# Two token groups' shared expert moved behind the routed blocks in the second FFN

## The chip, the core and the metric

One core of a Trainium2 chip runs the whole program. The metric is device time in microseconds (us); the kernel before takes 670.16 us (median of 3 runs, 668.26 to 670.74). One execution was profiled. It took 667.51 us, of which 665.6 us lie between its first and its last instruction (the span).

## The reference

A "macaron" block on 2048 tokens of width 512: half an FFN, one attention, half an FFN, each with a layer norm before it and a residual sum behind it.

```
x = x + 0.5 * ffn(layernorm(x))
x = x + attention(layernorm(x))      # 4 sequences of 512, one head of 128
x = x + 0.5 * ffn(layernorm(x))

def ffn(x):                          # 16 routed experts, 2 per token, one shared expert
    scores = softmax(x @ router_w + router_b) + router_bias
    keep the 2 best of 4 groups of experts, then the 2 best experts in them
    y = sum over the 2 chosen: score * ((silu(x@w1+b1) * (x@w2+b2)) @ w3 + b3)
    z = silu(x@sw1+sb1) * (x@sw2+sb2) @ sw3 + sb3
    return y + z
```

Both FFNs use the same weights.

## The kernel before

The 2048 tokens are 16 tiles of 128, in four groups of four tiles. Every engine has its own instruction list, written out by hand; the lists meet at semaphores, and each list runs strictly in its written order. So the order of the calls at the end of each engine's block is the schedule.

Values are kept as a high and a low fp16 part, and a product is three fp16 matmuls (high x high, high x low, low x high; `product`, L637 to L642).

An FFN has two parts. The **shared part** of a group g (`shared_part`, one function of that name in each of the lists of GpSimd, ScalarE and TensorE) has four gate-up steps m = 0 to 3 on TensorE, 12 matmuls of 512 columns each (L641), and then a down part, L724 to L731, for four tiles. Steps 0 and 1 give the first 128 inner columns (f = 0), steps 2 and 3 the second (f = 1). Between them stands a chain over three engines for each f: ScalarE takes silu (L494) of the even step and adds the bias of the odd one (L500), GpSimd multiplies the two (L358), ScalarE rounds the product to its high part (L486), GpSimd subtracts to get the low part (L360), and only then can TensorE run the down matmuls of that f. ScalarE copies each tile's result out of PSUM (L518), two buffers deep, and GpSimd adds it to `x` (L369).

The **routed part** starts with logits for each tile: the normalized tile is transposed on TensorE (L650), copied by ScalarE as the high part (L471, which also stores the tile to DRAM, L470), reduced to the low part by VectorE (L974), and multiplied with the router's weights (L663, L668; `router`). `fill` issues one tile's transposes and then the router of the tile before. VectorE then chooses experts (`route_choose`, L1105 on), with one `exp` on ScalarE in its middle (`router_exp`, L564); counts and running counts per expert come from TensorE (`prefix`, L748 to L752); VectorE turns them into slots (`route_slots`, L1153 to L1188), TensorE into a table (`table`, L762), VectorE into gather and scatter indices (`route_index`, L1195 to L1212). Then 47 **blocks** of 128 rows of one expert each: GpSimd gathers the rows from DRAM (L376), four in flight; TensorE transposes (L856), gate-up (L872 to L879), down (L894 and L641 again); VectorE copies the result into one of four output buffers `yo` (L1238), which lie in `xT[2]`, the memory that held group 2's transposed tokens; GpSimd scatters it to DRAM (L382).

At the end each tile's two results are loaded back from DRAM by SyncE's queue (`load_results`, L313), once all scatters have landed, and VectorE adds them to `x` with their gates, two instructions a tile (`combine`, L964 and L966). ScalarE's queue stores the tile to the output (L625).

In the second FFN (index l = 1) the shared groups come in the order 1, 3, 2, 0 (`TURN[1]`). `BEFORE[1]` = 3 says that three of them stand before the blocks, and group 0 behind them. The last group's four tiles ("f1", 3) are transposed beside the gate-up steps of group 1 (`last_rows`). `prefix` stands between gate-up and down of group 3, `table` behind the third gate-up step of group 2.

`u` in the code counts shared parts over both FFNs (u = 4 to 7 in the second). Group 1, the first of the second FFN, is called group 1 below, and so on.

## Time and profile before

| | value |
|---|---|
| runs, median (lowest to highest) | 670.16 us (668.26 to 670.74) |
| profiled execution, its time | 667.51 us |
| its span, first to last instruction | 665.6 us |
| TensorE busy, share of the span | 553.4 us, 83% |
| VectorE busy | 479.8 us, 72% |
| GpSimd busy | 322.7 us, 48% |
| ScalarE busy | 229.7 us, 35% |
| mean granted TensorE clock | 0.943 |
| chain that ended last | PE 58%, DVE 26%, issue 6% |

The shares are means over stages that have different limits: TensorE is full for long stretches in the blocks, and does nothing in the last 19 us. The chain that ended last, followed back from the final instruction, goes through VectorE's `combine` to the last scatter, through all 47 blocks on TensorE, and ahead of them through the choice of experts on VectorE. In the traces PE is TensorE, DVE is VectorE, ACT is ScalarE, POOL is GpSimd and SP is SyncE.

### The profile page before, as it was taken

How to read it: one execution, taken by the hardware profiler on the slowest of the kernel's cores; microseconds unless marked ns; L12 is line 12 of the kernel's file. 1: busy time of each engine (PE TensorE's matmuls, PEld its weight loads, DVE VectorE, ACT ScalarE, POOL GpSimd, SP SyncE). 2: the span in 40 equal slices, each digit the busy share in tenths (PEclk: the TensorE clock that was granted, in tenths of full speed). 3: DMA queues.
4: the chain of work that ended last, by engine and by line, in shares of the span. 5: the costliest groups of instructions: out<-in, count | busy, mean ns of one | idle time of the engine just before them, and what ended most of it. 6: DMA issues, size and time to landing. Idle time of an engine off the chain costs nothing.

```text
span 665.6 us, 11142 instructions
## 1 busy us (share of the span) xinstructions
PE 553.4 (83%) x3716; PEld 368.1 (55%) x3716; DVE 479.8 (72%) x1013; ACT 229.7 (35%) x457; POOL 322.7 (48%) x296
## 2 busy tenths in 40 slices
PE   1586787849999999809779999989979999999970
PEld 1243333327777777505538576544457777777520
DVE  3889899767777777659887653739927777777498
ACT  1335665253333233103515252443332333332120
POOL 0364354566777776402240303035487777776360
PEclk9988997969999999958998999999989999999985
DMA  9875700144454521083300000110036355420099
GB/s 326 308 288 203 299 1 1 46 113 154 147 170 145 179 97 33 2 315 96 95 32 33 33 33 4 61 65 0 1 94 192 135 176 158 153 96 17 17 389 352
DMA packets 35554, 84.15 MB, mean 126 GB/s; under 512 B 8618, under 2 KB 8746, under 8 KB 34352
## 3 DMA queue, kind: packets, MB, share of 16 engines
q0 software_dynamic: 15040, 33.60, 15.9%
q1 hardware_dynamic: 13408, 37.13, 15.4%
q10 hardware_dynamic: 7056, 12.74, 5.0%
q8 instruction: 34, 0.56, 0.4%
q14 instruction: 16, 0.13, 0.1%
HBM read 61.92 MB, written 37.22 MB: 149 GB/s over the span
## 4 chain that ended last, share of the span: by engine, by line
PE 58%; DVE 26%; issue 6%; ACT 3%; DMA 3%; POOL 3%; ACTq 0%; DVEq 0%; POOLq 0%; SPq 0%
PE bank L641 13%; PE bank L875 6%; PE bank L876 6%; PE bank L879 6%; PE bank L856 6%; DVE x L966 4%; DVE w L983 4%; DVE x L964 4%; PE bank L894 3%; DVE st L992 3%; PE bank L775 2%; PE bank L817 2%; PE bank L809 2%; PE bank L782 2%; PE bank L650 2%
## 5 line engine op out<-in xcount | busy, mean ns | idle before, releaser
L382 POOL DMA_INDIRECT y_d<-xT,sidx x94 | 95.1, 1012 | 59.2 <-DVE xT L1238 54.5
L376 POOL DMA_INDIRECT work<-xn_d,gidx x94 | 97.6, 1038 | 32.1 <-issue 26.3
L875 PE MATMUL bank<-w,xT 128*128 x376 | 88.8, 276 | 0.0
L876 PE MATMUL bank<-w,xT 128*128 x376 | 88.7, 276 | 0.0
L569 ACT ACTIVATE xT<-bank 128x128 f32<-128x128 f32 x94 | 26.1, 278 | 169.8 <-PE bank L879 169.8
L351 POOL TENSOR_TENSOR rstd<-veps,mhalf 128x4 f32<-128x4 f32 x12 | 13.4, 1120 | 145.7 <-DVE veps L1001 145.7
L641 PE MATMUL bank<-xT,sw 128*128 128x512 f16 x336 | 79.0, 393 | 4.4 <-ACT shared L494 2.2
L1217 DVE TENSOR_TENSOR xT<-xT,bank 128x128 f32<-128x128 f32 x94 | 27.1, 288 | 76.1 <-ACT xT L569 76.1
L641 PE MATMUL bank<-w,work 128*128 x282 | 76.2, 379 | 0.0
L1229 DVE TENSOR_TENSOR xT<-bank,xT 128x512 f16<-128x512 f32 x94 | 63.9, 681 | 10.4 <-ACT xT L575 10.4
L1238 DVE COPY xT<-bank 128x512 f32<-128x512 f32 x94 | 64.0, 681 | 0.9 <-PE bank L641 0.9
L575 ACT ACTIVATE xT<-bank 128x512 f16<-128x512 f32 x94 | 56.0, 597 | 16.0 <-PE bank L856 16.0
L856 PE MATMUL bank<-keep,work 128*128 128x128 f32 x376 | 57.5, 276 | 4.1 <-DMA work<-xn_d,gidx 3.9
L641 PEld LDWEIGHTS bank<-xT,sw 128*128 128x128 f16 x336 | 32.9, 100 | 44.7 <-issue 7.2
L879 PE MATMUL bank<-w,xT 128*128 x376 | 57.2, 275 | 0.0
L650 PE MATMUL bank<-keep,xn 128*128 128x128 f32 x144 | 24.4, 308 | 34.0 <-DVE xn L1017 33.9
L369 POOL TENSOR_TENSOR x<-x,work 128x512 f32<-128x512 f32 x32 | 42.8, 1349 | 19.0 <-ACT work L518 18.6
L983 DVE SCALAR_TENSOR_TENSOR w<-w 128x512 f16<-128x512 f32 x46 | 42.2, 933 | 8.7 <-ACT w L589 8.3
L856 PEld LDWEIGHTS bank<-keep,work 128*128 128x128 f32 x376 | 44.4, 142 | 6.6 <-DMA work<-xn_d,gidx 4.4
L650 PEld LDWEIGHTS bank<-keep,xn 128*128 128x128 f32 x144 | 19.6, 158 | 46.3 <-DVE xn L1017 25.4
L875 PEld LDWEIGHTS bank<-w,xT 128*128 128x128 f16 x376 | 37.2, 99 | 14.1
L471 ACT ACTIVATE xT<-bank 128x512 f16<-128x512 f32 (+1 forms) x44 | 25.7, 596 | 51.0 <-PE bank L650 49.7
(183 smaller groups left out, 1106.8 us busy)
## 6 DMA issues: line engine op xcount, KB each, us to landing
xT<-y_d SPq DMA_DIRECT2D x16, 512.0 KB, 6.6
w<-w_in SPq DMA_DIRECT2D x7, 1024.0 KB, 6.8
xn_d<-xn ACTq DMA_DIRECT2D x20, 256.0 KB, 2.0
work<-y_d SPq DMA_DIRECT2D x10, 512.0 KB, 7.1
x<-x_in SPq DMA_DIRECT2D x4, 1024.0 KB, 12.7
out<-x ACTq DMA_DIRECT2D x16, 256.0 KB, 5.4
w<-w_in SPq DMA_DIRECT2D x1, 3584.0 KB, 11.7
xn_d<-work ACTq DMA_DIRECT2D x12, 256.0 KB, 2.3
```

What stands on the lines that cost most here:

```text
L376: pool.indirect_dma_start(xg[:, s, :], None, xn_d[l][:, :], bass.IndirectOffsetOnAxis(ap=gidx[:, b:b + 1], axis=0), bounds_check=last_toke ...
L382: pool.indirect_dma_start(y_d[l][:, :], bass.IndirectOffsetOnAxis(ap=sidx[:, b:b + 1], axis=0), yo[:, s, :], None, bounds_check=last_resul ...
L575: nc.scalar.activation(xgT[:, b % AHEAD, :, 0, :], bank[b % 2][:, :].rearrange("p (c n) -> p c n", c=KC), ACT.Copy).then_inc(gTc_s, 1)
L641: ins = pe.matmul(o, lhs(l_part), rhs(r_part), start=start and l_part + r_part == 0, stop=stop and l_part == 1)
L650: ins = pe.transpose(bank[k % 2][:, c * P:(c + 1) * P], xn_slots[XN_AT[LN_AT[kind, g, i]]][:, c * P:(c + 1) * P], ident)
L856: ins = pe.transpose(bank[s][:, c * P:(c + 1) * P], xg[:, r, c * P:(c + 1) * P], ident)
L875: pe.matmul(o, xgT[:, r, c, 0, :], weights(c, 0), start=False, stop=False)
L876: pe.matmul(o, xgT[:, r, c, 0, :], weights(c, 1), start=False, stop=False)
L879: ins = pe.matmul(o, xgT[:, r, c, 1, :], weights(c, 0), start=False, stop=(c == KC - 1))
L983: ve.scalar_tensor_tensor(out=low, in0=w, scalar=WS, in1=high, op0=ALU.mult, op1=ALU.subtract).then_inc(wlo_s, 1)
L1229: ve.tensor_tensor(xgT[:, r, :, 1, :], bank[b % 2][:, :].rearrange("p (c n) -> p c n", c=KC), xgT[:, r, :, 0, :], ALU.subtract).then_inc(g ...
L1238: ve.tensor_copy(yo[:, r, :], bank[6 + b % 2][:, :]).then_inc(yo_s, 1)
```

## The change

In the second FFN only groups 1 and 3 run their shared part ahead of the blocks; groups 2 and 0 run it behind them (`BEFORE[1]` from 3 to 2). Group 2's transposed tokens must live through the blocks for that, so `yo` moves from `xT[2]` into `shared`, the memory of the shared part's activations, for both FFNs. ScalarE's first silu behind the blocks waits until all scatters have read `yo`. The four last tiles are transposed in one row behind the first gate-up step. `router_exp` moves on ScalarE from behind the whole activation chain of group 1 to behind its step m = 1. `prefix` moves to behind the third gate-up step of group 3, `table` to behind all of group 3. GpSimd issues the first four gathers by themselves rather than between group 2's additions. SyncE's queue stores the output between its loads, which use six places rather than eight. The last eight tiles' `combine` each waits for its own addition of z.

```diff
-        yo = ex2[:, :].rearrange("p (s n) -> p s n", s=RING)
+        yo = shared[:, :].rearrange("p (s n) -> p s n", s=RING)
...
-        BEFORE = [G, G - 1]
+        BEFORE = [G, G - 2]
...
-        YIN_AT = [0, 1, 2, 3, 6, 7, 4, 5] + [0, 1, 6, 7] * 2 + [2, 6, 7, 8, 9, 10, 11, 12] * 2
+        LAST = [2, 6, 7, 10, 11, 12]
+        YIN_AT = [0, 1, 2, 3, 6, 7, 4, 5] + [0, 1, 6, 7] * 2 + [LAST[n % len(LAST)] for n in range(NT)]
...
@@ SyncE
-            for l in range(2):
-                for t in range(NT):
-                    load_results(l, t)
+            for t in range(NT):
+                load_results(0, t)
+            for m in range(len(LAST)):
+                load_results(1, m)
+            for m, t in enumerate(TILES[1]):
+                sp.wait_ge(comb_s, NT + m + 1)
+                sp.dma_start(out[t * P:(t + 1) * P, :], x[:, t, :]).then_inc(out_s, 16)
+                if m + len(LAST) < NT:
+                    load_results(1, m + len(LAST))
+            sp.wait_ge(out_s, 16 * NT)
...
@@ GpSimd
-                early = u == l * G + BEFORE[l] - 1
+                early = u == G - 1
...
             for g in TURN[1][:BEFORE[1]]:
                 shared_part(1, g)
+            rows_ready(1)
+            for b in range(RING):
+                gather(1, b)
             experts(1)
...
@@ ScalarE and TensorE
-            last_rows = [[("f1", 3, 0)], [("f1", 3, 1), ("f1", 3, 2)], [("f1", 3, 3)], []]
+            last_rows = [[("f1", 3, i) for i in range(GT)], [], [], []]
...
@@ ScalarE
+                        if m == 0 and u == l * G + BEFORE[l]:
+                            for s in range(RING):
+                                act.wait_ge(put_s[s], ring_base(l + 1, s))
                         nc.scalar.activation(sh_h[:, f, :], bank[3][:, :], ACT.Silu, ...
...
                     for tile in beside[m] if beside else share(beside_gate_up, m):
                         copy_T(*tile)
+                    if l and m == 1 and u == G:
+                        router_exp(l)
                     if m == 2:
                         high_part(0)
...
                 high_part(1)
-                if between:
-                    between(l)
...
-            shared_part(1, 1, beside=last_rows, between=router_exp)
-            for g in TURN[1][1:BEFORE[1]]:
-                shared_part(1, g)
+            shared_part(1, 1, beside=last_rows)
+            shared_part(1, 3)
             experts(1)
             for g in TURN[1][BEFORE[1]:]:
                 shared_part(1, g)
-
-            for m, t in enumerate(TILES[1]):
-                act.wait_ge(comb_s, NT + m + 1)
-                act.dma_start(out[t * P:(t + 1) * P, :], x[:, t, :]).then_inc(out_s, 16)
-            act.wait_ge(out_s, 16 * NT)
...
@@ TensorE
-                        if u == 2 * G - 1 and i == 0:
-                            pe.wait_ge(yo_s, 2 * NB)
+                        if u == l * G + BEFORE[l] and i == 0:
+                            pe.wait_ge(yo_s, (l + 1) * NB)
...
-            shared_part(1, 3, between=prefix)
-            shared_part(1, 2, within=table)
+            shared_part(1, 3, within=prefix)
+            table(1)
             experts(1)
+            shared_part(1, 2)
             shared_part(1, 0)
...
@@ VectorE
-                if n == NT + GT * BEFORE[1]:
-                    ve.wait_ge(zadd_s, 2 * NT)
+                if m >= GT * BEFORE[l]:
+                    ve.wait_ge(zadd_s, n + 1)
```

Three places show what now stands in a row. (The changed file's line numbers are some 7 to 13 higher from the lists on.)

ScalarE, second half of group 1's activation chain. Before (L494 silu, L500 bias, L486 high part, L564 `exp`):

```order
L494 ACTIVATE shared<-bank,keep 128x512 [waits shared_out_done,shared_gate_up_done]
L470 DMA xn_d<-work 128x512 [waits transposed]
L471 ACTIVATE work<-bank 128x4x128
L486 ACTIVATE shared<-shared 128x512 [waits shared_mul_done]
L500 ACTIVATE shared<-bank,keep 128x512 [waits shared_mul_done,shared_gate_up_done]
L486 ACTIVATE shared<-shared 128x512 [waits shared_mul_done]
L564 ACT_TABLE_LOAD
L564 ACTIVATE bank<-bank 128x256 [waits router_exp_in]
```

and after the change (L507 silu, L513 bias, L496 high part, L577 `exp`):

```order
L513 ACTIVATE shared<-bank,keep 128x512 [waits shared_mul_done,shared_gate_up_done]
L577 ACT_TABLE_LOAD
L577 ACTIVATE bank<-bank 128x256 [waits router_exp_in]
L507 ACT_TABLE_LOAD [waits shared_out_done]
L507 ACTIVATE shared<-bank,keep 128x512 [waits shared_gate_up_done]
L496 ACTIVATE shared<-shared 128x512 [waits shared_mul_done]
L513 ACTIVATE shared<-bank,keep 128x512 [waits shared_mul_done,shared_gate_up_done]
L496 ACTIVATE shared<-shared 128x512 [waits shared_mul_done]
```

The `exp`, with its wait for VectorE's logits, now stands ahead of the silu of step 2, both high parts and the bias of step 3 of group 1; its table load and the one for silu behind it moved with it.

TensorE, the way into the blocks. Before, behind the down part of group 3 (L641 gate-up of group 2, L762 `table`):

```order
L731 MATMUL bank<-b,sel_sb 128x512
L641 MATMUL bank<-xT,sw 128x512 [waits shared_act_done,transposed_low_parts]
L641 MATMUL bank<-xT,sw 128x512 x11
L641 MATMUL bank<-xT,sw 128x512 [waits shared_act_done]
L641 MATMUL bank<-xT,sw 128x512 x11
L641 MATMUL bank<-xT,sw 128x512 [waits shared_act_done]
L641 MATMUL bank<-xT,sw 128x512 x11
L762 MATMUL bank<-work 128x48 [waits onehots_ready]
L762 MATMUL bank<-work 128x48 x15
L762 MATMUL bank<-work 128x48 [waits onehots_ready]
L762 MATMUL bank<-work 128x48 x15
L641 MATMUL bank<-xT,sw 128x512 [waits shared_act_done]
```

and after the change (L769 `table`, L863 the first two blocks' transposes, L879 the first block's gate-up):

```order
L738 MATMUL bank<-b,sel_sb 128x512
L769 MATMUL bank<-work 128x48 [waits onehots_ready]
L769 MATMUL bank<-work 128x48 x15
L769 MATMUL bank<-work 128x48 [waits onehots_ready]
L769 MATMUL bank<-work 128x48 x15
L863 MATMUL bank<-keep,work 128x128 [waits gathered0,indices_ready]
L863 MATMUL bank<-keep,work 128x128 x3
L863 MATMUL bank<-keep,work 128x128 [waits gathered1]
L863 MATMUL bank<-keep,work 128x128 x3
L868 TENSOR_LOAD eid [waits expert_numbers_ready]
L879 MATMUL bank<-b,eoh 128x256 [waits block_transposed_copied]
```

Between group 3's down part and the first block nothing is left but `table` and its two waits.

GpSimd, behind the blocks. Before (L382 scatters, L358 product, L360 low part, L369 addition to `x`):

```order
L382 DMA y_d<-xT,sidx 4096x512 [waits block_out_ready] x9
L358 TENSOR_TENSOR shared<-shared 128x512 [waits shared_act_done]
L360 TENSOR_TENSOR shared<-shared 128x512 [waits shared_high_parts]
L358 TENSOR_TENSOR shared<-shared 128x512 [waits shared_act_done]
L360 TENSOR_TENSOR shared<-shared 128x512 [waits shared_high_parts]
L369 TENSOR_TENSOR x<-x,work 128x512 [waits shared_out_copied] x4
```

and after the change (L389, L365, L367, L376):

```order
L389 DMA y_d<-shared,sidx 4096x512 [waits block_out_ready] x9
L365 TENSOR_TENSOR shared<-shared 128x512 [waits shared_act_done]
L367 TENSOR_TENSOR shared<-shared 128x512 [waits shared_high_parts]
L365 TENSOR_TENSOR shared<-shared 128x512 [waits shared_act_done]
L367 TENSOR_TENSOR shared<-shared 128x512 [waits shared_high_parts]
L376 TENSOR_TENSOR x<-x,work 128x512 [waits shared_out_copied] x4
L365 TENSOR_TENSOR shared<-shared 128x512 [waits shared_act_done]
L367 TENSOR_TENSOR shared<-shared 128x512 [waits shared_high_parts]
L365 TENSOR_TENSOR shared<-shared 128x512 [waits shared_act_done]
L367 TENSOR_TENSOR shared<-shared 128x512 [waits shared_high_parts]
L376 TENSOR_TENSOR x<-x,work 128x512 [waits shared_out_copied] x4
```

Two shared groups instead of one stand between the last scatter and the last addition to `x`.

## Rows read from the trace of the kernel before

**Rows 1.** Timeline, PE and DVE, last tiles' logits: start, us, engine, line, [idle before].
```profile
431.09 0.66 PE L650 MATMUL bank<-keep,xn 128*128 128x128 f32 x4 [0.91 <-DVE xn L1017]
432.78 0.69 DVE L974 TENSOR_TENSOR work<-bank,work 128x512 f16<-128x512 f32 x1 [0.38 <-ACT work L471]
442.76 0.18 PE L663 MATMUL bank<-rw,work 128*128 128x32 f16 x1
```
**Rows 2.** Timeline, ACT, group 1 of the second FFN.
```profile
426.44 1.28 ACT L494 ACT_TABLE_LOAD   x1
430.21 0.69 ACT L494 ACTIVATE shared<-bank,keep 128x512 f32<-128x512 f32 x1 [2.48 <-PE bank L641]
...
442.78 0.69 ACT L500 ACTIVATE shared<-bank,keep 128x512 f32<-128x512 f32 x1 [1.30 <-PE bank L641]
444.85 0.63 ACT L486 ACTIVATE shared<-shared 128x512 f16<-128x512 f32 x1 [1.38 <-POOL shared L358]
445.50 1.28 ACT L564 ACT_TABLE_LOAD   x1
446.79 0.37 ACT L564 ACTIVATE bank<-bank 128x256 f32<-128x256 f32 x1
```
**Rows 3.** Timeline, DVE, choice of experts to the indices.
```profile
444.36 0.43 DVE L1110 TENSOR_TENSOR bank<-bank,s 128x256 f32<-128x256 f32 x1
447.19 0.42 DVE L1113 TENSOR_REDUCE s<-bank 128x16 f32<-128x256 f32 x1 [2.40 <-ACT bank L564]
...
461.97 0.42 DVE L1156 TENSOR_TENSOR work<-bank,keep 128x256 f32<-128x256 f32 x1
...
479.18 0.21 DVE L1200 TENSOR_TENSOR gidx<-work 128x48 uint32<-128x48 f32 x1
```
**Rows 4.** Timeline, POOL, group 1's products and additions, first gathers.
```profile
443.55 1.27 POOL L358 TENSOR_TENSOR shared<-shared 128x512 f32<-128x512 f32 x1 [0.84 <-ACT shared L500]
445.56 1.15 POOL L360 TENSOR_TENSOR shared<-shared 128x512 f16<-128x512 f32 x1 [0.74 <-ACT shared L486]
448.08 4.94 POOL L369 TENSOR_TENSOR x<-x,work 128x512 f32<-128x512 f32 x4 [1.37 <-ACT work L518]
...
484.98 1.11 POOL L376 DMA_INDIRECT work<-xn_d,gidx  x1 [0.16 <-issue]
...
487.62 1.02 POOL L376 DMA_INDIRECT work<-xn_d,gidx  x1 [0.16 <-issue]
```
**Rows 5.** Timeline, PE, from group 1's down part to the first block.
```profile
446.77 0.39 PE L727 MATMUL bank<-sw,shared 128*128 128x512 f16 x1 [0.62 <-POOL shared L360]
...
450.44 10.52 PE L641 MATMUL bank<-work,sw 128*128 128x512 f16 x48
461.19 0.56 PE L748 MATMUL bank<-work,ones 128*128 128x16 bf16 x16 [0.22 <-DVE work L1143]
...
491.10 1.07 PE L856 MATMUL bank<-keep,work 128*128 128x128 f32 x4 [1.94 <-DMA work<-xn_d,gidx]
492.16 0.37 PE L872 MATMUL bank<-b,eoh 128*128 128x256 bf16 x1
```
**Rows 6.** Busy time by stretch: us, PE, PEld, DVE, ACT, POOL, PEclk, DMA, GB/s.
```profile
491.00:495.00 4.00, 3.90 (x20) 2.81 (x21) 1.38 (x2) 0.75 (x3) 3.65 (x4) 0.57 0.41 97
```
**Rows 7.** Timeline, PE and SP, behind the blocks.
```profile
626.19 10.52 PE L641 MATMUL bank<-xT,sw 128*128 128x512 f16 x48
...
646.54 0.38 PE L731 MATMUL bank<-b,sel_sb 128*128 128x512 bf16 x1
...
629.95 0.36 SPq L313 DMA_DIRECT2D work<-y_d  x1
```
**Rows 8.** Timeline, POOL and DVE, additions and combine at the end.
```profile
644.88 4.62 POOL L369 TENSOR_TENSOR x<-x,work 128x512 f32<-128x512 f32 x3 [0.39 <-ACT work L518]
...
645.07 1.64 DVE L966 SCALAR_TENSOR_TENSOR x<-work,gates,x 128x512 f32<-128x512 f32 x1
...
662.35 0.75 DVE L966 SCALAR_TENSOR_TENSOR x<-work,gates,x 128x512 f32<-128x512 f32 x1
```

More of the change, by code:

```diff
@@ L142, in macaron_kernel @@
         ex1 = xT[:, 1, :, :].rearrange("p c n -> p (c n)")
-        ex2 = xT[:, 2, :, :].rearrange("p c n -> p (c n)")
         xg = work[:, 2048:4096].rearrange("p (s n) -> p s n", s=RING)
@@ L471, in copy_T, with shared_part @@
                 nc.scalar.activation(dst, bank[k % 2][:, :].rearrange("p (c n) -> p c n", c=KC), ACT.Copy).then_inc(trc_s, 1)
-            last_rows = [[("f1", 3, 0)], [("f1", 3, 1), ("f1", 3, 2)], [("f1", 3, 3)], []]
-            def shared_part(l, g, beside_gate_up=(), beside_down=(), beside=None, between=None):
+            last_rows = [[("f1", 3, i) for i in range(GT)], [], [], []]
+            def shared_part(l, g, beside_gate_up=(), beside_down=(), beside=None):
                 u = SH(l, g)
@@ L682, in flush @@
                     router(*waiting.pop(0))
-            last_rows = [[("f1", 3, 0)], [("f1", 3, 1), ("f1", 3, 2)], [("f1", 3, 3)], []]
+            last_rows = [[("f1", 3, i) for i in range(GT)], [], [], []]
             TABLE_BEHIND = 2
```

## The prediction

> **What bounds the kernel now.** I read the end of the chain of waits first, to see which stages the end hangs on, and then the timeline of each engine in three stretches. From 443 to 479 us the path is VectorE's choice of experts. It starts when the last tile's logits are done, at 442.94 us [rows 1], stops once for ScalarE's `exp` (2.40 us of idle time ahead of 447.19) and ends with the gather indices at 479.39 [rows 3]. TensorE fills this stretch with groups 1, 3 and 2, and `prefix` at 461.19 had waited 0.22 us for VectorE, not the other way round [rows 5]. From 479.39 to 492.16 the path is the way into the blocks: the first gather was issued only at 484.98, behind group 2's products on GpSimd, the second at 487.62, behind an addition [rows 4]; the second block's rows landed at 491.10, and the first block's gate-up began at 492.16 [rows 5]. Then 47 blocks keep TensorE full until 626.19 [rows 7]. I call this moment X. Behind X, group 0's shared part ends on TensorE at 646.92 (X + 20.7) [rows 7], the loads of results start at 629.95, and VectorE's `combine` of 16 tiles ends at 663.10 [rows 8], 2.5 us ahead of the end of the span at 665.6. So the tail is X + 39.4 long, and its end is VectorE's.
>
> **The change, part by part.** It shortens the way into the blocks and lengthens the tail; the rest is to size both.
>
> *Logits.* Now the four last tiles' transposes and routers stand in a row. One tile's way over three engines, transposes to low part, takes from 431.09 to 433.47, 2.4 us [rows 1]. The third tile's transposes stand behind the first tile's router, so two such ways follow one another: 431.09 + 2.4 + 0.2 + 2.4 + 0.2 (routers) = 436.3. Then three gate-up steps stand ahead of the last router (48 matmuls take 10.52 us [rows 5], so 2.6 a step): 436.3 + 7.8 + 0.2 = 444.3, against 442.94. The row of transposes costs 1.4 us.
>
> *The `exp`.* VectorE hands it over 1.85 us behind the last logits (442.94 to 444.79 [rows 1, 3]): 446.15. Its table load, 1.28 us [rows 2], stands on ScalarE right behind the bias of step 1 and is done long before; that a load doesn't wait with its function shows at 426.44, where it ran 2.5 us ahead of the silu that then waited for TensorE [rows 2]. From load's end to VectorE's next step took 447.19 - 446.78 = 0.4, so VectorE goes on at 446.6, 0.6 earlier than before.
>
> *What is queued behind that wait.* ScalarE stands at `exp` from about 440 to 446.5, and behind it stand silu of step 2, both high parts and the bias of step 3; GpSimd's second product and TensorE's down part wait for these. From 446.5: table load 1.28, silu 0.7, high part 0.63 (449.2, the first down matmul may start), bias 0.69, GpSimd's product 1.27, high part 0.63, low part 1.15 [rows 2, 4] with some 0.2 of handing over: 453.2. From the matmul that waited for that low part to the next group's gate-up before took 446.77 to 450.44, 3.7 us [rows 5]. TensorE has then stood from 444.3 to 449.2, nearly 5 us; behind an idle time of 1.94 us at 491 the granted clock was 0.57 of full over 4 us [rows 5, 6], a large part at 1.2 GHz. I add 0.5 for that, since most matmuls in it wait anyway: group 3 starts at 457.4, 7.0 later than at 450.44. With all 26 down matmuls at half speed (0.43 for 0.215 us, from 10.52 / 48) it would be up to 3 more; with none, 0.5 less.
>
> *`prefix`.* It follows three gate-up steps: 457.4 + 7.8 = 465.2, against 461.19. Now it is late for VectorE, whose choice is done at 460.5. The counts take 0.56 [rows 5]; L1156 moves from 461.97 [rows 3] to 465.8, by 3.8, and everything behind it by as much. Group 3's fourth step and down part lie beside VectorE's work. `table`'s second half, behind idle time, may cost 0.4 more at half clock: indices at 479.39 + 4.2 = 483.6.
>
> *Gathers.* They no longer wait for group 2. The second goes out 1.3 us behind the first (1.11 and the gap [rows 4]), at 485.0, and 3.48 later (487.62 to 491.10 [rows 4, 5]) its rows are there: 488.5 against 491.10. **The way into the blocks gains 2.6 us.** The bounds: 0.5 lost if TensorE's half clock lasts as long as above, 3.5 gained with the full clock all through.
>
> *Blocks.* The same 47, the same instructions; `yo` in other memory costs nothing that a row here shows. So X moves to 623.6.
>
> *Tail.* ScalarE's new wait for the scatters ends where the loads start, X + 3.8 [rows 7]; TensorE needs its silu for step 2 only at X + 5.2: nothing, with 1.4 to spare. SyncE now holds a load behind a store; six places instead of eight make the seventh load wait for the first `combine`, some 10 us ahead of its use: nothing. Group 2 takes the place that group 0 had, beside the same first `combine`s: X + 20.7 [rows 7]. Group 0 follows: gate-up 10.4, X + 31.1. Its first addition starts 5.3 later, as group 1's did (442.76 to 448.08 [rows 1, 4], the chain over ScalarE and GpSimd in it), and takes 1.24 (4.94 / 4 [rows 4]): X + 37.7. Twelve tiles are combined by then, at the pace of before. The last four, eight instructions of VectorE, each wait for their own addition. Where both engines run, an addition takes 1.54 (4.62 / 3) and a `combine` instruction 1.64 [rows 8], against 1.24 and 0.75 alone. So three more additions last until X + 42.3; in these 4.6 us VectorE does 2.8 instructions; the other 5.2 take 0.73 each, 3.8: X + 46.1. The last store takes 2.5 as before: **X + 48.6, 9.2 us longer than X + 39.4.**
>
> [...] In the rows an addition and a `combine` instruction share 1.6 us, less than the 2.0 that both take in turn [rows 4, 8]. [...]
>
> [...] The `exp` at 446.79 began 0.01 us behind its load's end [rows 2]. The Trainium skill (ScalarE: Activation LUTs, "What ACT_TABLE_LOAD costs") states about 1.38 us of draining beside a load of 1.28. By it the silu behind `exp`, and so `prefix`, would be 1.4 us later, and the gain 1.2; this trace's row has no such pause.
>
> **Sum.** -2.6 + 9.2 = +6.6 us on the profiled execution's 667.51, 674.1. The median of the runs lies 2.65 above that execution; on 670.16 the forecast is 676.8 us.
>
> **Rivals.**
> *It comes out even.* Group 2 keeps the full clock and runs like group 1 (10.4 and 7.7 for the down part, X + 18.1), group 0 too (X + 36.2), the additions end 2.4 behind (group 1: 450.6 on TensorE, 453.02 on GpSimd [rows 4]), and one `combine` (1.45) and the store follow: X + 42.6, 3.2 longer; less 2.6 is +0.6, 670.8 us. For it: VectorE is idle while group 0 runs, so the contention of group 2 need not return. Against it: before, group 0 in the place of group 2 needed 20.7, and VectorE needs two instructions for each addition.
> *Faster.* `prefix` starts when the choice is done, 460.5, because ScalarE's chain of group 1 hides beside TensorE's work; indices at 478.8, the second gather's rows at 483.7, a gain of 7.4; with the short tail +3.2 that is -4.2, 666.0 us. It decides at the counts: before 461, the gain is there. Against it: the silu of step 2 stands behind `exp` in ScalarE's list, and two gate-up groups can't pass.
> *Much slower.* The half clock lasts through group 1's down part (3 us more) and meets group 0 as it met group 2, whose place took 20.7 instead of 18.1 (2 us more, some of it hidden by VectorE): +10.6, 680.8 us. For it: TensorE now has waits of 5 us at 444 and again ahead of the blocks.
> *The stores don't help.* Moving them to SyncE lets the first leave 15 us earlier, but the end hangs on the last one: no time of its own.
>
> **How the numbers follow.** Forecast 0.65, even 0.17, faster 0.05, much slower 0.13. What can be told from no change is about 0.5%, 3.4 us. Part of the forecast's own spread (half a dozen estimates of 0.5 to 2 us) falls under +3.4: same 0.2, faster 0.05, slower 0.75. The range goes from 669.0 to 683.0: below it lies the faster case and the lower half of the even one, above it the upper edge of much slower.
>
> **What would show it.** In the profile after: last logits near 444.3 and `exp` right behind VectorE; an idle TensorE of nearly 5 us ahead of group 1's down part; counts near 465; the first block's gate-up near 489.5; TensorE's end of the blocks near 623.6; two shared groups behind it, the second's additions beside the last `combine`s; VectorE idle for several us ahead of tile 12. It is wrong if `prefix` waits for VectorE, if the first gate-up of a block comes before 487, or if the last `combine` ends within 42 us of X.

## The result and the profile after

The changed kernel takes 678.12 us (median of 4 runs, 676.32 to 678.84), the kernel before 669.40 beside it: a ratio of 1.0125, with a 95% interval of 1.0095 to 1.0156. That is 8.7 us slower, where 6.6 had been forecast. The profiled execution took 677.73 us, with a span of 675.8.

The two profiled executions are 10.2 us apart. 1.6 of these stand there already at the start of the second FFN: group 1's first gate-up begins at 427.42 us before and at 429.02 after. They are older than any work that the change moves: VectorE's first step on the logits of the first FFN stands at 70.13 and 71.67. So places are counted below from that matmul (the "entry"), and in the tail from X, here the end of the last block's last matmul (0.16 behind the start that stood for it in the prediction). Columns: time before, after, the difference, and the difference that the prediction gave. (The logits count as handed over when VectorE's last step ahead of `exp` ends.)

| from the entry, us | before | after | shift | predicted |
|---|---|---|---|---|
| logits handed to `exp` | 17.37 | 20.00 | +2.6 | +1.4 |
| group 3's gate-up starts | 23.02 | 31.78 | +8.8 | +7.0 |
| experts chosen | 33.71 | 34.65 | +0.9 | -0.6 |
| counts (`prefix`) start | 33.77 | 39.55 | +5.8 | +4.0 |
| indices done | 51.97 | 56.53 | +4.6 | +4.2 |
| second block's rows there | 63.68 | 62.53 | -1.2 | -2.6 |
| X, end of the blocks | 198.93 | 197.41 | **-1.5** | -2.6 |
| **from X:** last addition ends | 23.15 | 42.35 | +19.2 | +19.0 |
| last `combine` ends | 36.75 | 46.59 | +9.8 | +9.2 |
| end of the span | 39.20 | 49.37 | **+10.2** | +9.2 |

-1.5 + 10.2 = +8.7: with the 1.6 at the entry left out, the two profiles differ by as much as the medians. The page of the kernel after, busy time of each engine and the engines' shares in the chain that ended last:

```profile
PE 560.0 (83%) x3716; PEld 370.2 (55%) x3716; DVE 483.1 (71%) x1013; ACT 230.3 (34%) x457; POOL 324.1 (48%) x296
PE 61%; DVE 23%; issue 6%; ACT 4%; POOL 3%; DMA 2%; ACTq 0%; DVEq 0%; POOLq 0%; SPq 0%
```

Busy times are within 7 us of before and tell nothing; only the chain leans more on TensorE (58% before). The stages tell more. First the timeline of TensorE and of ScalarE around the `exp` (start us, us, engine, line, operation, instructions, in brackets the idle time before and what ended it), for the kernel after:

```profile
438.01 8.97 PE L648 MATMUL bank<-xT,sw 128*128 128x512 f16 x36
452.09 0.59 PE L731 MATMUL bank<-sw,shared 128*128 128x512 f16 x1 [4.92 <-ACT shared L496]
460.80 7.93 PE L648 MATMUL bank<-work,sw 128*128 128x512 f16 x36
468.57 0.55 PE L755 MATMUL bank<-work,ones 128*128 128x16 bf16 x16
...
441.84 0.69 ACT L513 ACTIVATE shared<-bank,keep 128x512 f32<-128x512 f32 x1 [3.06 <-PE bank L648]
442.54 1.28 ACT L577 ACT_TABLE_LOAD   x1
449.06 0.37 ACT L577 ACTIVATE bank<-bank 128x256 f32<-128x256 f32 x1 [5.23 <-DVE bank L1118]
449.44 1.28 ACT L507 ACT_TABLE_LOAD   x1
450.74 0.69 ACT L507 ACTIVATE shared<-bank,keep 128x512 f32<-128x512 f32 x1
```

Read it against [rows 2, 5]. Before, ScalarE worked off group 1's chain and had the `exp` last; now it stands 5.23 us in front of the `exp`, with silu, high parts and bias behind it, and TensorE stands 4.92 us (predicted: nearly 5) for the first of these. Group 3's gate-up therefore starts at 460.80, and the counts that follow it have no idle time of their own in front of them: they wait in TensorE's list, not for VectorE.

VectorE and GpSimd, the same stretch, kernel after:

```profile
447.21 0.42 DVE L1113 SCALAR_TENSOR_TENSOR work<-bank,keep 128x256 f32<-128x256 f32 x1 [7.70 <-PE bank L670]
449.46 0.42 DVE L1121 TENSOR_REDUCE s<-bank 128x16 f32<-128x256 f32 x1 [0.43 <-ACT bank L577]
469.23 0.42 DVE L1164 TENSOR_TENSOR work<-bank,keep 128x256 f32<-128x256 f32 x1 [4.76 <-PE bank L755]
485.34 0.21 DVE L1208 TENSOR_TENSOR gidx<-work 128x48 uint32<-128x48 f32 x1
...
485.83 1.90 POOL L383 DMA_INDIRECT work<-xn_d,gidx  x1 [2.87 <-DVE gidx L1208]
488.04 1.01 POOL L383 DMA_INDIRECT work<-xn_d,gidx  x1 [0.31 <-issue]
```

VectorE's wait for `exp` went from 2.40 us [rows 3] to 0.43, as predicted, but a wait of 4.76 us for the counts stands in its place. GpSimd's first gather waits for the indices alone now, and the second follows it instead of an addition [rows 4].

The tail of the kernel after, GpSimd's additions and VectorE's last `combine`s:

```profile
662.95 5.83 POOL L376 TENSOR_TENSOR x<-x,work 128x512 f32<-128x512 f32 x4 [1.37 <-ACT work L531]
...
664.25 1.74 DVE L972 SCALAR_TENSOR_TENSOR x<-work,gates,x 128x512 f32<-128x512 f32 x1 [4.02 <-POOL x L376]
666.03 1.63 DVE L974 SCALAR_TENSOR_TENSOR x<-work,gates,x 128x512 f32<-128x512 f32 x1
667.58 1.75 DVE L972 SCALAR_TENSOR_TENSOR x<-xT,gates,x 128x512 f32<-128x512 f32 x1
...
672.26 0.75 DVE L974 SCALAR_TENSOR_TENSOR x<-work,gates,x 128x512 f32<-128x512 f32 x1
```

VectorE is idle for 4.02 us ahead of tile 12, then three of its instructions run at 1.6 to 1.8 us beside the additions, and the others at 0.75 [rows 8]. The first addition starts at X + 36.5, the last ends at X + 42.35; the prediction's places for them, 36.4 and 42.3, are 36.2 and 42.1 from this X.

The program's end, kernel after: the instructions of line 57, which stands for the end of every engine's list (name, count: duration in ns minimum/median/maximum, first and last start).

```profile
L57 POOLq DRAIN  x1: 9392/9392/9392, 666.2 to 666.2; - x1
L57 SPq DRAIN  x1: 7/7/7, 675.4 to 675.4; - x1
```

GpSimd's queue ends with a DRAIN that is over at 675.6, 6.79 us after its last addition ended (668.78). In the kernel before it was over at 656.3, some 9 us before the end, and so out of sight. Now it ends even a little later than SyncE's list (675.4), which waits for the last store. The prediction had not seen it.

### The profile page after: what moved, and what is told of

Read it like the earlier page. It is cut to its first block, busy times and chain, and to the rows that moved or that the text cites. A ratio compares the mean times of both kernels' runs of the same rounds, so it can differ in the third digit from the quotient of the medians.

```text
span 675.8 us, 11151 instructions
## 1 busy us (share of the span) xinstructions
PE 560.0 (83%) x3716; PEld 370.2 (55%) x3716; DVE 483.1 (71%) x1013; ACT 230.3 (34%) x457; POOL 324.1 (48%) x296
## 4 chain that ended last, share of the span: by engine, by line
PE 61%; DVE 23%; issue 6%; ACT 4%; POOL 3%; DMA 2%; ACTq 0%; DVEq 0%; POOLq 0%; SPq 0%
PE bank L648 16%; PE bank L882 6%; PE bank L883 6%; PE bank L886 6%; PE bank L863 6%; PE bank L901 3%; DVE st L1000 3%; DVE w L991 3%; DVE x L972 3%; DVE x L974 2%; PE bank L782 2%; PE bank L816 2%; PE bank L824 2%; PE bank L657 2%; PE bank L879 2%
## 5 line engine op out<-in xcount | busy, mean ns | idle before, releaser
L389 POOL DMA_INDIRECT y_d<-shared,sidx x94 | 95.1, 1012 | 59.7 <-DVE shared L1246 54.7
L358 POOL TENSOR_TENSOR rstd<-veps,mhalf 128x4 f32<-128x4 f32 x12 | 13.4, 1121 | 144.7 <-DVE veps L1009 144.7
L1246 DVE COPY shared<-bank 128x512 f32<-128x512 f32 x94 | 64.0, 681 | 0.9 <-PE bank L648 0.9
L863 PE MATMUL bank<-keep,work 128*128 128x128 f32 x376 | 57.9, 278 | 8.0 <-DMA work<-xn_d,gidx 7.9
L376 POOL TENSOR_TENSOR x<-x,work 128x512 f32<-128x512 f32 x32 | 43.2, 1366 | 23.4 <-ACT work L531 23.3
L863 PEld LDWEIGHTS bank<-keep,work 128*128 128x128 f32 x376 | 44.8, 143 | 10.2 <-issue 6.5
L991 DVE SCALAR_TENSOR_TENSOR w<-w 128x512 f16<-128x512 f32 x46 | 39.8, 883 | 8.7 <-ACT w L602 8.3
```

The lines of the kernel that those rows point to most:

```text
L389: pool.indirect_dma_start(y_d[l][:, :], bass.IndirectOffsetOnAxis(ap=sidx[:, b:b + 1], axis=0), yo[:, s, :], None, bounds_check=last_resul ...
L863: ins = pe.transpose(bank[s][:, c * P:(c + 1) * P], xg[:, r, c * P:(c + 1) * P], ident)
L991: ve.scalar_tensor_tensor(out=low, in0=w, scalar=WS, in1=high, op0=ALU.mult, op1=ALU.subtract).then_inc(wlo_s, 1)
L1246: ve.tensor_copy(yo[:, r, :], bank[6 + b % 2][:, :]).then_inc(yo_s, 1)
```

## Experiments

Each ratio is against the kernel before on the same chip, with its 95% interval.

**The new memory, queues and places with the old order.** Group 2 back in front of the blocks, and everything else of the order as before; `yo` in `shared`, the wait for the scatters, six places and SyncE's stores stay.

```diff
 (before)
-        yo = ex2[:, :].rearrange("p (s n) -> p s n", s=RING)
+        yo = shared[:, :].rearrange("p (s n) -> p s n", s=RING)
-  ... + [2, 6, 7, 8, 9, 10, 11, 12] * 2
+        LAST = [2, 6, 7, 10, 11, 12]
+  ... + [LAST[n % len(LAST)] for n in range(NT)]
+                        if m == 0 and u == l * G + BEFORE[l]:
+                            for s in range(RING):
+                                act.wait_ge(put_s[s], ring_base(l + 1, s))
+            (the output's stores in SyncE's list, as in the change)
```

> The kernel before with only the memory and the queues of the change: block outputs in the shared activations' memory, ScalarE's wait for the scatters, six places, stores on SyncE; the order of all work as before. Theory (the 8.7 us come from where the two groups and the choice stand): within 1.5 us of before, so about 669 us. Rival (stores that hold up loads on SyncE's queue, fewer places, or outputs in other memory cost the time): 674 to 678 us, with VectorE waiting for loads between the combines.

Measured: 669.45 us, ratio 1.0002 (0.9982 to 1.0022). Every place of the table above is within 0.2 us of the kernel before, X + 39.36 at the end. These four edits cost and give nothing that shows, and by the interval no more than 1.5 us; what the change costs is in its order of work.

**`exp` back behind the activation chain.** After, with ScalarE's `exp` behind the last high part of group 1 again. The row of transposes stays.

```diff
 (after)
-                    if l and m == 1 and u == G:
-                        router_exp(l)
 ...
                 high_part(1)
+                if l and u == G:
+                    router_exp(l)
```

> The changed kernel with the router's exp on ScalarE back behind both high parts of group 1; the rows still in a row. Theory (ScalarE's wait at exp holds up group 1's down part, and with it prefix): group 1's down part ends some 6 us earlier, the counts then wait for the choice, which comes 1.9 us later; indices and everything behind them 3 us earlier, about 675 us. Rival (prefix is late because three gate-up steps stand ahead of it, or because of the half clock, wherever exp stands): within 1 us of 678.

Measured: 674.84 us, ratio 1.0095 (1.0059 to 1.0130). Group 3's gate-up starts 26.28 behind the entry instead of 31.78, and the counts wait for VectorE:

```profile
463.65 0.60 PE L755 MATMUL bank<-work,ones 128*128 128x16 bf16 x16 [2.81 <-DVE work L1151]
```

VectorE's choice is done later (36.96 instead of 34.65) and still the counts are 2.5 earlier, the second block's rows 2.1 and X 2.1. So the early `exp` costs about 2 us: it makes the choice faster, and what stands ahead of the counts in TensorE's list slower by more.

**The transposes spread again as well.** The same, and `last_rows` as in the kernel before. (The spread rows alone, with `exp` at step 1, were not tried: ScalarE's list would then hold copies of the last tiles behind an `exp` that needs them.)

```diff
 (the kernel above)
-            last_rows = [[("f1", 3, i) for i in range(GT)], [], [], []]
+            last_rows = [[("f1", 3, 0)], [("f1", 3, 1), ("f1", 3, 2)], [("f1", 3, 3)], []]
```

> As the run with exp behind the chain, and the last four tiles' transposes spread over the gate-up steps as before. Theory: logits 2.6 us earlier than in the changed kernel, so indices 4.5 us earlier in all, about 673.5 us; the tail as in the changed kernel, near 49.5 us behind the blocks. Rival (the row of transposes costs nothing, its idle time only moved): no more than the run with exp behind the chain, about 675.

Measured: 670.78 us, ratio 1.0032 (1.0011 to 1.0052), 2.7 us better than expected. Logits, choice and counts stand where they stood before (17.37, 33.71, 33.77), and GpSimd is free when the indices come:

```profile
461.86 0.60 PE L755 MATMUL bank<-work,ones 128*128 128x16 bf16 x16 [2.81 <-DVE work L1151]
...
478.29 1.11 POOL L383 DMA_INDIRECT work<-xn_d,gidx  x1 [0.59 <-DVE gidx L1208]
479.71 1.01 POOL L383 DMA_INDIRECT work<-xn_d,gidx  x1 [0.31 <-issue]
...
482.06 2.34 PE L863 MATMUL bank<-keep,work 128*128 128x128 f32 x8 [5.22 <-DMA work<-xn_d,gidx]
```

The second block's rows are there at 55.2 behind the entry, 8.5 earlier than before, and X is 9.2 earlier. So moving group 2 away is worth about 9 us at the entrance, and the row of transposes with the early `exp` gave 7.7 of these away (5.6 and 2.1) in these profiles. The sizes are rough: 0.8 of the 5.6 is the gap between the first two gathers, which was 2.20 us in the one kernel and 1.42 in the other; and three profiles with the same work up to X (after, and the two kernels below that change its tail alone) have X at 196.91, 197.41 and 198.78. By the ratios, 1.0125 and 1.0032, both together cost 6.2 us, and that includes a tail 1.2 us longer. The tail takes X + 48.13, 8.9 longer than before, which eats the rest. (The profiled execution, 667.87 us, is the fastest of ten; the median lies 1.8 above the kernel before.)

**Gathers ahead of group 2's second product, in the kernel before.** Can the entrance be had without moving group 2? GpSimd issues the first two gathers before the product of f = 1, and ScalarE does `exp` ahead of the last high part.

```diff
 (before)
                 for f in range(SF):
+                    if f == 1 and l and early:
+                        rows_ready(l)
+                        gather(l, 0)
+                        gather(l, 1)
 ...
-                high_part(1)
                 if between:
                     between(l)
+                high_part(1)
```

> The kernel before (three groups ahead of the blocks) with two edits: the first two gathers ahead of group 2's second product on GpSimd, and exp between the bias of step 3 and the last high part of group 1. Theory (the way into the blocks before was bound by gathers that stood behind group 2's products and additions): the first block's gate-up at about 489.5 instead of 492.2 and without a spell at half clock, 664.7 us. Rival (the gathers' delay of the second product pushes group 2's down part by as much): 668 to 669.

Measured: 668.32 us, ratio 0.9999 (0.9984 to 1.0014). My theory fell and the rival held. The gathers go out at 52.5 and 53.9 behind the entry, 5 and 6 us earlier, but the product stands behind them, and TensorE waits for it:

```profile
480.33 1.12 POOL L379 DMA_INDIRECT work<-xn_d,gidx  x1 [0.59 <-DVE gidx L1203]
481.75 1.01 POOL L379 DMA_INDIRECT work<-xn_d,gidx  x1 [0.31 <-issue]
482.79 1.27 POOL L362 TENSOR_TENSOR shared<-shared 128x512 f32<-128x512 f32 x1
...
484.78 0.39 PE L727 MATMUL bank<-sw,shared 128*128 128x512 f16 x1 [2.17 <-ACT shared L489]
...
486.83 0.63 PE L727 MATMUL bank<-sw,shared 128*128 128x512 f16 x1
487.26 0.63 PE L728 MATMUL bank<-sw,shared 128*128 128x512 f16 x1
```

Group 2's down part ends 63.64 behind the entry instead of 61.29, and the first block's gate-up stands at 64.87 against 64.74. 0.7 of these 2.35 us is the later high part; behind that wait of 2.17 us (0.87 before) the next matmuls start 0.43 us apart instead of 0.215 (granted clock 0.50 from 486 to 489, the 1.2 GHz level), which makes the other 1.6. The blocks' first transposes follow the down part at once. With group 2 in front, TensorE's own list is the bound of the entrance, and this order on GpSimd does not shorten it.

**Group 0's `combine` without a wait, its additions behind.** In the tail VectorE waited 4.02 us for GpSimd. Here VectorE runs through, GpSimd adds z after it, and the stores wait for GpSimd.

```diff
 (after)
-                sp.wait_ge(comb_s, NT + m + 1)
+                sp.wait_ge(comb_s if m < NT - GT else zadd_s, NT + m + 1)
 ...
+                    if u == 2 * G - 1:
+                        pool.wait_ge(comb_s, 2 * NT - GT + i + 1)
 ...
-                if m >= GT * BEFORE[l]:
+                if GT * BEFORE[l] <= m < NT - GT:
                     ve.wait_ge(zadd_s, n + 1)
```

> The changed kernel, but for group 0 alone VectorE's combine no longer waits for the addition of z; GpSimd adds z to the combined tile, and the store waits for that. Theory (the tail ends with VectorE's eight instructions that each wait for an addition and then contend with the next): the tail falls from 49.5 to about 45 us, 673.8 us in all. Rival (the chain of group 0 over ScalarE and GpSimd, or the last stores, set the end): within 1.5 us of 678.

Measured: 680.48 us, ratio 1.0177 (1.0142 to 1.0213): slower than the change itself, and my theory fell. The last `combine` does end 3.4 us earlier (X + 43.18), the last addition 2.2 later (X + 44.59). But the end is at X + 51.61, 7.0 behind that addition. (X itself stands 1.4 us later than in after, with the same work ahead of it.) GpSimd's last addition, SyncE's last store, and the two DRAINs:

```profile
668.94 1.26 POOL L378 TENSOR_TENSOR x<-x,work 128x512 f32<-128x512 f32 x1 [0.69 <-DVE x L976]
670.23 0.33 SPq L348 DMA_DIRECT2D out<-x  x1
...
L57 POOLq DRAIN  x1: 8075/8075/8075, 668.9 to 668.9; - x1
L57 SPq DRAIN  x1: 7/7/7, 672.5 to 672.5; - x1
```

The last store is done by 672.5, and the span goes on to 677.2. The only thing that lasts until 677.0 is GpSimd's DRAIN. In this kernel and in the three with GpSimd's additions last (after, and the two with `exp` moved back) the end is 7.0 us behind the last addition, whatever VectorE and the stores do. This is a new theory, and it needs a test of its own.

**One late operation on GpSimd, in the kernel before.** A multiplication of 128x4 behind the last `combine`, whose result nobody reads.

```diff
 (before)
                 shared_part(1, g)
+            pool.wait_ge(comb_s, 2 * NT)
+            pool.tensor_tensor(rstd[:, 0, :], veps[:, 0, :], mhalf[:, :], ALU.mult)
```

> The kernel before, with one 128x4 multiplication more on GpSimd behind the very last combine (its value is used by nobody). New theory, from the runs so far (GpSimd's drain at the program's end lasts 6.8 us from its last work, 668.78 to 675.57 in the changed kernel, and lay hidden before): the end moves from 2.5 to about 7 us behind the last combine, +4.5 us, 673.5 us. Rival (the drain was only waiting for something else, or is long only behind large additions): within 1 us of before, 669.

Measured: 674.06 us, against 667.52 for the kernel before: ratio 1.0083 (1.0054 to 1.0111). The operation, and the drain behind it:

```profile
665.17 0.20 POOL L454 TENSOR_TENSOR rstd<-veps,mhalf 128x4 f32<-128x4 f32 x1 [13.68 <-DVE x L968]
...
L57 POOLq DRAIN  x1: 7008/7008/7008, 665.1 to 665.1; - x1
L57 ACTq DRAIN  x1: 8/8/8, 667.3 to 667.3; - x1
```

Everything up to the last `combine` is as before (X + 36.84), ScalarE's list with the stores is over at 667.3, and the end comes at 672.4, X + 44.13. An operation of 0.20 us at the end costs 4.9 us of tail in the two profiles, 5.5 by the ratio.

**Group 0's z on VectorE.** If GpSimd's last work is the trouble, let VectorE read group 0's z from PSUM and add it itself. ScalarE's copies and GpSimd's additions of group 0 go.

```diff
 (after)
-                for i in range(GT):
+                for i in range(GT if u < 2 * G - 1 else 0):
 ...
+            def add_z(m):
+                n, t = NT + m, TILES[1][m]
+                ve.wait_ge(z_s, n + 1)
+                ve.wait_ge(comb_s, n + 1)
+                ve.scalar_tensor_tensor(out=x[:, t, :], in0=bank[5 + n % 3][:, :], scalar=0.5 / (WS * WS), in1=x[:, t, :],
+                                        op0=ALU.mult, op1=ALU.add).then_inc(zc_s, 1)
 ...
-            for t in range(NT):
+            for t in range(NT - GT + 2):
                 combine(1, t)
+            add_z(NT - 4)
+            ...
```

> The changed kernel, but for group 0 alone z goes from PSUM to x on VectorE, one instruction a tile (0.75 us) behind combine, without ScalarE's copy and GpSimd's addition; GpSimd's last work is then the low part. Theory (the end is GpSimd's drain behind its last addition, and within 0.3 us of it VectorE's last combine): drain over at about X + 42, VectorE's end at X + 43.3 and the store at X + 45.7 instead of 49.4; 674.4 us. Rival (the end hangs on TensorE's two groups alone): the last matmul stays at X + 39, but nothing else moves, 678.

Measured: 674.84 us, ratio 1.0103 (1.0072 to 1.0134). VectorE's last row and the two DRAINs that matter:

```profile
668.81 0.69 DVE L1358 SCALAR_TENSOR_TENSOR x<-bank,x 128x512 f32<-128x512 f32 x1
...
L57 POOLq DRAIN  x1: 8303/8303/8303, 660.3 to 660.3; - x1
L57 SPq DRAIN  x1: 7/7/7, 671.9 to 671.9; - x1
```

The drain is over at 668.6 and hidden again; the tail is X + 45.79, 3.6 shorter than after, as expected (45.7). VectorE ends 3.4 us earlier, as its instructions behind GpSimd's last work take 0.69 to 0.75 us instead of 1.6 to 1.8 beside the additions. That this reaches the end needs GpSimd off it: in after the DRAIN alone, 6.79 us behind the last addition, would have held the end at X + 49.1. The edit takes away both at once, and no run parts them further.

**Both together.** After, with the transposes spread, `exp` between group 1's last bias and last high part, and the edit above.

```diff
 (after; and add_z as above)
-            last_rows = [[("f1", 3, i) for i in range(GT)], [], [], []]
+            last_rows = [[("f1", 3, 0)], [("f1", 3, 1), ("f1", 3, 2)], [("f1", 3, 3)], []]
 ...
-                    if l and m == 1 and u == G:
-                        router_exp(l)
 ...
+                if l and u == G:
+                    router_exp(l)
                 high_part(1)
```

> The changed kernel with rows spread as before, exp between the bias of step 3 and the last high part, and group 0's z on VectorE. Theory: indices 2 us earlier than with exp behind the whole chain, tail as in the run with z on VectorE: 670.8 - 1.9 - 3.7 = 665.2 us. Rival (prefix waits for TensorE's three gate-up steps, so an earlier choice gives nothing): 667.

Measured: 666.61 us, ratio 0.9979 (0.9964 to 0.9994): X 190.88 behind the entry (8.1 earlier than before), the tail X + 45.66 (6.5 longer). That is nearer to the rival's 667 than to 665.2, though not for the rival's reason: the counts do follow the choice, 2.1 us earlier than with `exp` behind the whole chain (31.68 against 33.77).

```profile
460.52 0.56 PE L757 MATMUL bank<-work,ones 128*128 128x16 bf16 x16 [0.47 <-DVE work L1153]
```

But the indices are only 1.0 earlier (48.91 against 49.92), the second block's rows 0.2, as the second gather follows the first by 2.20 us again, and X is 1.2 later. So an `exp` ahead of the last high part is not shown to help.

**Group 2's z on VectorE too.** The same edit for group 2, its additions ahead of the `combine`s of tiles 5 and 6.

```diff
 (the kernel above)
-                for i in range(GT if u < 2 * G - 1 else 0):
+                for i in range(GT if u < 2 * G - 2 else 0):
 ...
             for t in range(NT - GT + 2):
+                if t in (5, 6):
+                    add_z(2 * t - 2)
+                    add_z(2 * t - 1)
                 combine(1, t)
```

> As the run with the front and the tail mended, and group 2's z too goes from PSUM to x on VectorE, so that GpSimd adds nothing behind the blocks. Theory (in the tail VectorE is the bound, and each of GpSimd's additions costs it about 0.9 us of contention, more than the 0.67 of an own addition from PSUM; the addition in a row before took 5 contended combine instructions of 1.64 to 1.75 us): tail 1 to 1.5 us shorter, 665.3 us where that run has 666.6. Rival (the contention comes from GpSimd's products and low parts; the additions were free beside VectorE): tail longer by the four additions, 2.7 us, 669.

Measured: 665.13 us against 669.14, ratio 0.9948 (0.9926 to 0.9969): 4.0 us faster than the kernel before by the medians, 3.5 by the ratio, and the best of all. The total came out as expected, its reason did not. The tail is X + 45.48, only 0.2 shorter than with group 0 alone; X is 1.7 earlier. There the second gather followed the first by 1.42 us instead of 2.20, in a stretch of code that is the same. Four `combine` instructions (tiles 5 and 6) lose their contention and take 0.75 us instead of 1.64 to 1.76, and four additions of 0.69 us come in their place. The `combine`s that slide into group 0's products still meet four contended instructions (1.5 to 1.8 us), and TensorE's group 2 takes 20.6 us instead of 19.0.

## Why the prediction held in sum, and where its steps missed

The shift was forecast as +6.6 us and measured as +8.7: the entrance came out 1.1 us worse and the tail 1.0 us worse, so the errors did not cancel. That 676.8 lies only 1.3 us below the measured 678.12 is in part chance: the kernel before ran at 669.40, not at the 670.16 that the forecast was put on.

*The way in: right in kind, 1.1 to 1.5 us too good.* The step that was mis-sized is the logits, +2.6 instead of +1.4. It priced the gate-up steps 1 to 3 ahead of the last router at the full pace of 0.22 us a matmul. The same 36 matmuls take 8.97 us there and 7.93 in group 3, in the rows above. Busy time by stretch, kernel after (us; PE, PEld, DVE, ACT, POOL; granted clock; DMA share; GB/s):

```profile
432.00:438.00 6.00, 3.48 (x40) 2.58 (x41) 3.99 (x7) 2.29 (x4) 0.06 (x1) 0.89 0.35 134
438.00:441.00 3.00, 3.00 (x17) 1.15 (x14) 0.69 (x1) 0.60 (x1) 0.00 (x0) 0.64 0.22 87
441.00:444.00 3.00, 3.00 (x15) 1.36 (x14) 0.00 (x0) 1.97 (x2) 1.26 (x1) 1.00 0.00 0
449.00:454.00 5.00, 1.78 (x4) 0.46 (x5) 4.08 (x16) 3.44 (x5) 1.98 (x2) 0.64 0.01 2
```

and the same in the kernel before, where gate-up stands between these waits:

```profile
430.00:442.00 12.00, 9.98 (x75) 5.73 (x75) 4.67 (x8) 4.97 (x8) 2.15 (x3) 1.00 0.23 88
```

While the four tiles' transposes and routers stand in a row, TensorE is busy for 3.48 of 6 us: each waits for another engine, as the routers did for VectorE's low part.

```profile
435.13 0.24 PE L670 MATMUL bank<-rw,work 128*128 128x32 f16 x3 [1.33 <-DVE work L982]
436.48 0.24 PE L670 MATMUL bank<-rw,work 128*128 128x32 f16 x3 [0.50 <-DVE work L982]
```

Behind that the gate-up meets a granted clock of 0.64 of full for 3 us, that is the 1.2 GHz level for a part of them, and then the full one. In the kernel before the granted clock was 1.00 from 430 to 442, and in the run with the transposes spread again 1.00 from 435 to 442. The prediction had charged half clock behind the long wait alone. That one it had about right (449 to 454, kernel after): TensorE took 4.5 us from the last low part to group 3, against 3.7 + 0.5 put in. So group 3 started 1.8 us late against the prediction, 1.2 of it from the logits, and the counts with it.

*Indices: +4.6 for +4.2,* by errors that cancel, which is luck: the counts came 1.8 later than predicted, but VectorE took 16.1 us from there to `gidx`, against 17.2 in [rows 3]; 0.95 of that is one small cast (L1170 before, L1178 after), 1.13 us in the one profile and 0.18 in the other. And the 0.4 for a slow `table` did not come: its second half took 0.57 us in both.

*The gathers.* The second was to follow the first by 1.3 us; the first took 1.90 us, not 1.11 [rows 4], so it was 2.2. Where nothing stands between the two gathers, that spacing was 1.42 or 2.20, in code that is alike. The rows show one companion of it: VectorE's instruction on two inputs in SBUF that starts within 0.05 us of the first gather (L1216 in after) took 0.96 us in all four profiles with 2.20, and 1.03 in all four with 1.42. 1.90 is 0.96 + 0.94, so the long gather may have waited for all of it; no run tests that. With it the second block's rows gained 1.2 instead of 2.6.

*The blocks* kept their time within 0.4 us, and `yo`'s new memory cost nothing, as the run with the old order showed.

*The tail: the additions as priced, the last `combine` 0.65 us late, the end not understood.* Group 2 in group 0's place took 20.66 (predicted 20.7). Three additions beside three VectorE instructions took 4.59 us (predicted 4.6). One behind the other, 1.24 and 0.75 each, three pairs would have taken 6.0, so a part of the overlap stays. The first addition started 0.3 late and the last ended 0.2 late. VectorE's eight instructions took 8.8 us from the first addition's end, where the prediction had 8.4; with the late start this makes the last `combine` 0.65 late. The step that failed is the last: "the last store takes 2.5 as before". The end came 2.8 behind the last `combine`. The store does take 2.2 (it is done at 675.2, and SyncE's DRAIN over at 675.4), but GpSimd's DRAIN ends at 675.6, behind it. Here it cost only some 0.2 us because two ends nearly coincide, which is luck; in the run with the additions last that DRAIN alone held the end, 4.5 us behind the last store's.

*The table load.* In the rows of after, silu begins 0.02 us behind the load that follows `exp` (449.44 + 1.28 = 450.72, start 450.74), and the load for `exp` ran 5 us ahead of it. The 1.38 us of draining that the Trainium skill (ScalarE: Activation LUTs, "What ACT_TABLE_LOAD costs") states is not to be seen in either; here the measurement decides, and the prediction rightly left the pause out.

*The rivals.* "Faster" wanted the counts to follow the choice and gave a gain of 7.4 at the entrance for that. It did not happen in the changed kernel, for the reason put against it (silu behind `exp` in ScalarE's list); with rows and `exp` put back it does happen, and is worth 8.5. "Even" wanted a short tail: the additions do contend, as they did before. "Much slower" wanted the half clock to last through group 1's down part and 2 us more in the tail: 12 of the 28 down matmuls ran at half pace (0.43 us apart, up to 457.05), the rest 0.215 apart, and group 0 took 18.5 us on TensorE, not 20.7. "The stores don't help" is confirmed by the run with the old order.

What stays open: the 1.6 us between the two profiles at the entry, the gather's spacing of 1.42 or 2.20, what the gather's long first instruction waits for, and how much of the 1.5 us from the last but one kernel to the best (2.1 by the ratios) is the edit and not that spacing.

## What to carry to other kernels

An early start for one engine's wait is paid by everything behind it in that engine's list: before moving a waiting instruction forward, count what is queued behind it, and who waits for that. When work is taken off the way into a stage, put nothing back into it; the gain of about 9 us was there, and two rearrangements of the logits gave most of it away. Look at what each engine does after its last instruction, and let the one with the long epilogue finish early.

## What the runs showed of the hardware

GpSimd's queue ends 6.79 us after its last work, in all eleven kernels profiled (6.77 in the one with the late 128x4 multiplication), whether that work was an addition of 128x512, a low part, or 0.20 us on four columns. VectorE's last DRAIN is over about 0.1 us behind its last instruction; the queue that waits for the output's stores has a DRAIN of 7 or 8 ns. In the six kernels in which GpSimd's last work ended 10 us or more before the end of the span, its DRAIN was over 3 us or more before that end.

With GpSimd silent, a VectorE instruction that takes z from PSUM and `x` from SBUF took 0.69 us, one that reads both from SBUF 0.75; beside GpSimd's additions the latter took 1.6 to 1.8.
